# Moving weight loads and casts between the stages of a transformer layer with a mixture of experts

## What was changed

The four `ONCE` chunks are issued at the start of the shared expert instead of during its chunks 6 to 9. The gathers and transposes that ran with the shared expert's chunks 5 to 8 run with chunks 7 to 10. Of the 20 down casts that were spread over attention, two are issued between the ring's first loads, and the last two casts (30 and 31) at chunks 5 and 8 of the shared expert instead of behind it. Three chunks of the last two experts, (11, 4), (11, 6) and (10, 5), get a copy in bf16 in DRAM (`wgu_b`), cast after the shared expert's last chunk and after chunks 1 and 3 of the first expert; their later load into the ring reads that copy, still from GpSimd's queue.

```diff
+LATE_CHUNKS = ((NI, 4), (NI, 6), (NI - 1, 5))
+HEAD_CASTS = (3, 2, 3, 2, 2, 2, 2, 2)
...
+    WGU_B = dtmp("wgu_b", [len(LATE_CHUNKS) * 128, 32 * 128])
...
+    def chunk_cast(e, k):
+        pos, fc = LATE_CHUNKS[k]
+        r = 128 * (NF * ORDER[pos - 1] + fc)
+        e.dma_start(WGU_B[128 * k:128 * (k + 1), :], WGU[r:r + 128, :]
+                    ).then_inc(s_gcx, 16)
...
+        elif u in LATE_CHUNKS:
+            k = LATE_CHUNKS.index(u)
+            e.wait_ge(s_gcx, GCX0 + 16 * len(LATE_CHUNKS))
+            e.dma_start(tile[:], WGU_B[128 * k:128 * (k + 1), :]
+                        ).then_inc(s_gu[GU_SLOT[u]], 16)
...
-            n = i - WO_EARLY
-            pool_casts(e, NPRE0 + (5 * n + 1) // 2,
-                       NPRE0 + (5 * n + 6) // 2 if n < 7 else NPRE1)
+            n = NPRE0 + sum(HEAD_CASTS[:i - WO_EARLY])
+            pool_casts(e, n, n + HEAD_CASTS[i - WO_EARLY])
...
-        for u in RING[:RGU]:
-            load_gu(e, *u)
+        for i in range(RGU):
+            if i == 3:
+                pool_casts(e, NPRE1 - 2, NPRE1 - 1)
+            elif i == 5:
+                pool_casts(e, NPRE1 - 1, NPRE1)
+            load_gu(e, *RING[i])
...
         for fc in range(NF - RGU):
             load_after(e, 0, fc)
+            load_gu(e, *ONCE[fc])
         e.wait_ge(s_tkl, 16)
         for g in range(RYG):
             gather(e, g // 4 + 1, g % 4)
         for c in range(NF - RGU, NF):
-            if 5 <= c < 9:
-                g = c - 5 + RYG
+            if c >= 7:
+                g = c - 7 + RYG
                 gather(e, g // 4 + 1, g % 4)
             load_after(e, 0, c)
-            if 6 <= c < 10:
-                load_gu(e, *ONCE[c - 6])
-        pool_casts(e, NPRE1, NPRE)
+            if c == 5:
+                pool_casts(e, NPRE1, NPRE1 + 1)
+            elif c == 8:
+                pool_casts(e, NPRE1 + 1, NPRE)
+            elif c == 10:
+                chunk_cast(e, 0)
...
                 load_after(e, main, c)
+                if i == 0 and c in (1, 3):
+                    chunk_cast(e, (c + 1) // 2)
...
-            if 5 <= fc < 9:
-                if v == v_of(0, 5):
+            if fc >= 7:
+                if v == v_of(0, 7):
                     e.wait_ge(s_rd, R_POS)
-                gathered_transposed(1, 2 * (fc - 5) + th)
+                gathered_transposed(1, 2 * (fc - 7) + th)
```

More of the change, by code:

```diff
@@ L279, in build_nc @@
     s_qxc = sem("qx_cast")
-    s_mkl = sem("masks_ld")
+    s_mkl = sem("masks_ld_then_late_chunks_cast")
+    s_gcx, GCX0 = s_mkl, 16
     s_xr = [sem(f"x_prev_ld{i}") for i in range(3)]
@@ L1751, in dve_program @@
                     shared_hidden(v_of(0, fc) + th)
-                if 5 <= fc < 9:
-                    gathered_copied(1, 2 * (fc - 5) + th)
+                if fc >= 7:
+                    gathered_copied(1, 2 * (fc - 7) + th)
         def hidden_set(pos, fc, h):
```

## What the kernel has to compute

```python
# x: 8192 x 2048; 32 heads of 64, 8 key heads; D_FFN = 1408
xq = rms_norm(x @ wq.T, q_norm_w); xk = rms_norm(x @ wk.T, k_norm_w); xv = x @ wv.T
scores = einsum('bhtd,bhsd->bhts', xq, xk) * scale + bias      # alibi, window
out = softmax(scores) @ xv
x = layernorm(x + out @ wo.T)
gates = top2(softmax(x @ gate_w.T))                            # normed to sum 1
g = einsum('td,edf->etf', x, w_gate); u = einsum('td,edf->etf', x, w_up)
down = einsum('etf,efd->etd', silu(g) * u, w_down)
routed = einsum('te,etd->td', gates, down)
shared = (silu(x @ sw_gate) * (x @ sw_up)) @ sw_down
x = layernorm(x + routed + shared)
```

## Where the time went without the edit

| what | value |
|---|---|
| time, median of 3 runs | 1858.82 us (1836.64 to 1863.14) |
| the profiled execution, its own time | 1717.23 us |
| its span, slowest core | 1715.4 us (cores 1692.2 to 1715.4) |
| TensorE busy with matmuls | 1525.6 us (89%) |
| VectorE, ScalarE, GpSimd busy | 663.2, 592.1, 288.9 us |
| chain that ended last | PE 65%, DMA 27%, DVE 3%, issue 2% |
| moved by the core's DMA queues | 304.63 MB |

### Its profile

How to read it: one execution, slowest core, us unless ns; L and a number is a source line. 1 busy time by engine, 2 the same in 40 slices (tenths; PEclk the granted TensorE clock), 3 DMA queues, 4 the chain that set the end, 5 groups by cost and what they waited for, 6 DMA issues and landing times.

```text
span 1715.4 us, 26995 instructions; the slowest of 8 cores (1692.2 to 1715.4 us)
## 1 busy us (share of the span) xinstructions
PE 1525.6 (89%) x11677; PEld 922.5 (54%) x11732; DVE 663.2 (39%) x938; ACT 592.1 (35%) x776; POOL 288.9 (17%) x382
## 2 busy tenths in 40 slices
PE   4989996999999799989998887887899888988976
PEld 1434443666666445534475765766575766654632
DVE  2553664678778555631122221222121211202147
ACT  1211334999999412200012222231232223220213
POOL 3001001000000000041121522333222522110010
PEclk9999998999999999999999998998999999998988
DMA  9989898999999996798899999999999999999977
GB/s 154 168 135 128 110 110 118 132 117 133 127 114 119 128 241 168 214 183 166 141 151 185 227 172 196 218 259 163 188 223 229 202 181 201 207 242 222 221 235 275
DMA packets 66406, 304.63 MB, mean 178 GB/s; under 512 B 26976, under 2 KB 27488, under 8 KB 41568
## 3 DMA queue, kind: packets, MB, share of 16 engines
q0 software_dynamic: 49584, 202.66, 77.6%
q1 hardware_dynamic: 15264, 93.96, 16.5%
q10 hardware_dynamic: 1440, 6.29, 1.1%
HBM read 557.42 MB, written 93.48 MB: 379 GB/s over the span
## 4 chain that ended last, share of the span: by engine, by line
PE 65%; DMA 27%; DVE 3%; issue 2%; ACT 1%; POOL 1%; another core or an unknown queue 1%; POOLq 0%; DVEq 0%; ACTq 0%; SPq 0%
DMA gu<-wgu 10%; PE Sps L943 7%; PE AOps L972 7%; PE pd L1123 7%; PE pG L1093 6%; PE pU L1101 6%; DMA wd<-wdn_b,spidx 5%; PE pc L982 5%; PE pQ L899 5%; PE pU L1018 5%; PE pG L1008 4%; DMA Ygt<-y1d,idxall 3%; PE pV L878 3%; PE pK L856 3%; DMA xown<-xt 2%; DMA wd<-wdn_b 2%
## 5 line engine op out<-in xcount | busy, mean ns | idle before, releaser
L1274 ACT ACTIVATE F<-Sps 128x1024 bf16<-128x1024 f32 x288 | 280.2, 1024 | 18.4 <-PE Sps L950 18.4
L1303 ACT ACTIVATE gs<-pG 128x512 bf16<-128x512 f32 x143 | 85.3, 597 | 501.8 <-PE pG L1093 340.3
L1093 PE MATMUL pG<-ygT,gu 128*128 128x0 bf16 x1872 | 199.2, 257 | 45.0 <-DMA gu<-wgu 36.4
L1123 PE MATMUL pd<-wd,hT 128*128 128x0 bf16 x1364 | 198.0, 293 | 21.4 <-DMA wd<-wdn_b 10.6
L1093 PEld LDWEIGHTS pG<-ygT,gu 128*128 128x128 bf16 x1872 | 154.1, 102 | 64.7 <-DMA gu<-wgu 38.5
L1759 DVE TENSOR_TENSOR hT<-gs,pU 128x512 bf16<-128x512 bf16 x88 | 60.5, 688 | 327.2 <-PE pU L1101 316.9
L1101 PE MATMUL pU<-ygT,gu 128*128 128x0 bf16 x1872 | 185.6, 246 | 1.3 <-issue 1.3
L943 PE MATMUL Sps<-QTA,KTA 70*128 70x512 bf16 (+3 forms) x768 | 174.1, 328 | 6.0 <-DMA QTA<-r_all 5.8
L972 PE MATMUL AOps<-F,VA 128*128 128x512 bf16 (+3 forms) x768 | 172.0, 326 | 0.2 <-ACT F L1274 0.2
L1101 PEld LDWEIGHTS pU<-ygT,gu 128*128 128x128 bf16 x1872 | 150.6, 99 | 21.7 <-issue 1.7
L1123 PEld LDWEIGHTS pd<-wd,hT 128*128 128x128 bf16 x1364 | 94.0, 99 | 110.9 <-issue 12.5
(11 more groups left out here) (208 smaller groups left out, 1663.0 us busy)
## 6 DMA issues: line engine op xcount, KB each, us to landing
gu<-wgu POOLq DMA_DIRECT2D x95, 1024.0 KB
wdn_b<-wdn POOLq DMA_DIRECT2D x32, 1408.0 KB, 55.3
wd<-wdn_b SPq DMA_DIRECT2D x31, 1408.0 KB
wqT<-wqt POOLq DMA_DIRECT2D x8, 1024.0 KB, 64.4
woT<-wot POOLq DMA_DIRECT2D x16, 512.0 KB, 17.2
y1f<-ACC SPq DMA_DIRECT2D x8, 1024.0 KB, 5.4
rload<-pk SPq DMA_DIRECT2D x8, 1024.0 KB, 7.6
y<-fin SPq DMA_DIRECT2D x8, 1024.0 KB, 5.1
```

The costliest lines, as they stand in the source:

```text
L1093: i = e.matmul(pG[v % 2][:].shape_from_register(shape), w[:, 128 * a:128 * (a + 1)], yT[:, CAP * a:CAP * (a + 1)].shape_from_register(shap ...
L1123: i = e.matmul(pd[m % 3][:].shape_from_register(shapes[1 + a]), h[fc][:, 128 * a:128 * (a + 1)], w[:, 512 * fc:512 * (fc + 1)] .shape_from ...
L1274: e.activation(F[G % 4][:], Sps[G % 2][:], AF.Exp).then_inc(s_ae, 1)
L1303: e.activation(gs[v % 2][:], pG[v % 2][:], AF.Silu).then_inc(s_es, 1)
```

## Expected

From 900 us on transfers were taken to bind more than TensorE. The woT wait, -9, and a queue balance of -4.9 (-14.5 and +9.6) made about -14 us of 1858.82, or 1845 us, range 1815 to 1868.

## Measured

Change in run time: +0.92%.

The changed kernel is slower, by about 0.9%: its time over the time of the kernel before is 1.0092, with a 95% interval of 1.0074 to 1.0110. In 19 runs of each, the medians are 1735.39 us against 1719.27 us, so the difference is about 16 us. The 1858.82 us given ahead of the prediction came from three disturbed runs, and in its place 1719.27 us is the time to compare with. The prediction of -14 us would be a ratio of 0.992.

What follows compares the result with a forecast made beforehand.

Steps and rivals of the forecast that it cites:

- Two down casts from attention into the output projection: Attention to output projection: the casts fill free queue there, the last woT tile comes forward, its 9.0 us wait goes: -9.
- The gain on the other side of it: Output projection: bringing the last woT tile forward removes TensorE's 9.0 us wait for it, counted as -9.
- Four chunks with tiles of their own and two other down casts earlier: Shared expert: they start up to 70 us earlier and fill the gap at 800 to 850: -14.5 us of queue work.
- Three chunk casts: Near 880 to 900 us they add 20.7 us of queue, and give back 11.1 in the last two experts: +9.6.
- The later gathers: Shared expert: the first expert's gathers are used two chunks later, which was said to cost nothing.
- The strongest way to the other side: Second expert: chunk casts delay its gathers and chunks, all 20.7 us become waits, nothing returns: 1880 us; no chance of its own.
- the two other gains: The -9 us from the woT wait and the -14.5 us of queue work from earlier chunks and down casts.

## Looking back

### Why the prediction was wrong

It forecast -14 us, a kernel 0.8% faster, and the kernel is 0.9% slower. The main cause: two down casts that the change takes out of attention, and three chunk casts that it adds, are carried out just ahead of and within the stretch where the DMA queues are full, from about 700 us into the second expert, and there they delay the stores, gathers and chunk loads that TensorE waits for next. With these two parts undone, and all else of the change kept, the kernel took 0.9959 (0.9929 to 0.9990) of the time before instead of 1.0092.

**Two down casts from attention into the output projection, forecast as -9 us.** This is the step that failed: it counted the wait for a weight tile that goes, and put the cost of the casts at their new place at nothing, since 600 to 700 us had 20 us of free queue. The wait went, but the casts cost about 20 us there. The room was in the wrong place. Once the casts had left attention, the engines were at 0.52 in 600 to 640 us, where they had been at 0.97, and GpSimd issued only one chunk load there (618 us); its ring loads wait for the stores of the f32 rows one after another, and the casts, tied to these loads, came at 664 and 694 us, so that their work reached into 700 to 720 us, at 1.01 instead of 0.77. There the normed rows and the first hidden tiles are stored: in 700 to 725 us GpSimd's queue took 70.7% of the engines instead of 30.7%, the rows' stores landed after 22 to 23 us instead of 3 to 5, and TensorE stood still for 4 to 13 us for a hidden tile on every core, and ran at the lower clock behind it. The shared stage grew from 160.9 to 180.8 us. With the two casts back in attention alone it was 160.1 us and the ratio 1.003 (1.000 to 1.006): the part costs some 0.6%, or 10 us, of the two ratios. Issued some 110 us later instead, they left the shared stage at 160.8 us and made the first expert's units 22.8 us longer, and the ratio was 1.0107. So at both places tried outside attention the casts cost about the same, and the place only chose who waits. The gap at 600 to 640 us was not tried.

**The gain on the other side of it, 9.0 us of waiting for the last tile of the output projection's weights (woT).** It came between the two traced kernels: the output projection went from 130.6 to 120.3 us. But 9.0 us was read from one core; in the same trace two of the eight cores did not wait for that tile at all. In the kernels that have attention's casts as before, on other chips, that wait was 0 to 5 us and the output projection 123.1 and 125.1 us.

**Four chunks with tiles of their own and two other down casts earlier, forecast as -14.5 us.** The gap was filled: the share at 800 to 850 us rose from 0.71 to 1.03. The gain is about half of the forecast. The kernel that keeps only this part, with its later gathers, is 0.4% faster than before, about 7 us (1.0 - 0.9959, of 1719), by its interval 2 to 12 us. With these four chunks alone put back to their late place the ratio was 1.0128 (1.0053 to 1.0204), which cannot be told from 1.0092, so what the chunks give by themselves is not shown.

**Three chunk casts, forecast as +9.6 us.** The sign was right, and the term that was mis-sized is what they give back. The forecast had 20.7 us spent and 11.1 given back. With these casts taken out, the first two experts were 23.5 us shorter and the parts behind them 3 to 5 us longer. By the two kernels that have the down casts in attention, with and without chunk casts, 1.003 against 0.9959, they cost 0.7%, or 12 us. The amount of work was forecast well: over the whole span the packets of GpSimd's queue took about 10 us more (77.7% of 1726.2 us against 77.6% of 1715.4). Little of it comes back as time because TensorE waits for the bf16 copy of chunk (11, 4) all the same, 8.2 us instead of 11.05: its load takes 40 us from issue to landing, against 43 us as f32, nearly all of it behind other transfers.

**The later gathers, forecast as costless.** The forecast took for granted that rows used two chunks later only gain time. For the first expert's rows later was better, now that chunk loads stand ahead of them: with the old place of the gathers the shared stage took 203.7 us and the ratio was 1.018. But the second expert's gathers moved as well, behind the chunk casts, and the wait for gathered rows grew from 8.0 to 24.4 us on core 3. Without the chunk casts it was zero, so the shift alone made no such wait; and with the old place of the gathers the first two experts took 185.7 us, as before the change, chunk casts and all. So the 19 us lost there may belong to the two together; that the shared stage stood still for 23 us ahead of it, in which the queue can empty, keeps this open.

**The strongest way to the other side** was told nearly as it happened for the chunk casts: all of their queue time fell on waits. It was priced at 20.7 us with the two other gains kept out, and the true sum was 16; of the two down casts it said nothing. In the differences of the ratios the 16 us part into about +10 for the two down casts, +12 for the chunk casts and -7 for the rest. These are steps from one kernel to the next, so that they add up is no check of them; the kernels ran on different chips, each against the kernel before, and each ratio is uncertain by 0.2 to 0.3%, so the shares are good to about 6 or 7 us. As a ratio its range reached up to 1.005, which was too low.

### What to carry to other kernels

A mean share of free queue over a long stretch is no room for a transfer: look at it in slices of 20 us, at the moment when the transfer will be issued, and at what is stored or gathered in the next 50 us. Where a queue is full from one point on, expect a transfer moved past that point to cost its whole time: here 19 us of casts cost 20 to 23 us at each of the two places tried, and behind the first stall TensorE's granted clock was also down, at 0.73 in 760 to 770 us. Before bringing forward work that will save time at the end, check that the start of the later load, and not its length, is what is waited for.

### What the runs showed of the hardware

In the kernel where the four chunks with tiles of their own are put back to their late place, four of the eight cores show no wait for a hidden tile. There TensorE still lost the time, in the midst of a group of 16 matmuls, and the profile shows nothing that it waited for. Timeline of core 5:

```profile
740.10 0.38 PE L1043 MATMUL pU<-y1T,gu 128*128 128x512 bf16 x1 [1.16 <-issue]
743.01 0.38 PE L1043 MATMUL pU<-y1T,gu 128*128 128x512 bf16 x1 [2.54 <-issue]
745.90 0.59 PE L1043 MATMUL pU<-y1T,gu 128*128 128x512 bf16 x1 [2.51 <-issue]
748.05 0.58 PE L1043 MATMUL pU<-y1T,gu 128*128 128x512 bf16 x1 [1.57 <-issue]
```

Single matmuls start 2 to 3 us apart, 9.4 us of idle time in all, while the DMA share of 740 to 760 us is 1.07; the granted clock there is 0.74. The kernel before has it too, 4.5 us near 752 us on core 3, where the share of 740 to 760 us is 1.07 as well. The page lists a DMA queue of kind instruction, q8, which moved one packet in 735 to 760 us on that core 5. That instructions arrive late because the DMA engines are full would fit, but no run isolated it, and the cause stays open.
